# Expert layers of a mixture-of-experts tower: two tiles at a time, with the first layer's weights stationary

**Profiler page.** One profiled execution on the slowest core, in us unless ns is written; L12 is line 12 of the kernel. 1 busy time (PEld: TensorE's weight loads), 2 busy tenths in 40 slices (PEclk: granted clock), 3 DMA queues, 4 the chain that ended last, 5 costly groups with the idle time before them and its releaser, 6 DMA issues.

```text
span 218.1 us, 4452 instructions
## 1 busy us (share of the span) xinstructions
PE 203.5 (93%) x1239; PEld 175.5 (80%) x1242; DVE 130.9 (60%) x319; ACT 110.3 (51%) x198; POOL 90.5 (41%) x94
## 2 busy tenths in 40 slices
PE   7999999999999899989999999999999999999900
PEld 3578876877888788888999999999999999999900
DVE  1787886767799668885555554555445654554300
ACT  4687677978684715215454423545335453344400
POOL 0000899999723410506544422344322442202340
PEclk9999999999999799999999999999999999999975
DMA  6998980999997200003323213232123321122222
GB/s 176 340 340 319 419 331 3 319 348 387 373 202 129 75 27 0 26 1 57 66 48 44 28 27 48 48 48 24 27 45 48 48 34 23 16 24 27 24 24 24
DMA packets 16939, 25.18 MB, mean 115 GB/s; under 512 B 1600, under 2 KB 13120, under 8 KB 16800
## 3 DMA queue, kind: packets, MB, share of 16 engines
q1 hardware_dynamic: 12080, 18.99, 24.9%
q0 software_dynamic: 4704, 6.03, 17.7%
q10 hardware_dynamic: 144, 0.01, 0.0%
HBM read 20.31 MB, written 4.72 MB: 115 GB/s over the span
## 4 chain that ended last, share of the span: by engine, by line
PE 70%; DMA 8%; DVE 6%; issue 6%; ACT 3%; POOL 2%; SPq 1%; DVEq 0%; POOLq 0%; ACTq 0%
PE bank L1024 16%; PE bank L1025 16%; PE bank L1026 15%; PE bank L1298 6%; DMA out_rows<-y_w,scatter_idx 4%; DMA xg<-xn_rows,gather_idx 3%; PE bank L1051 2%; PE bank L1052 2%; PE bank L1046 2%; PE bank L1270 2%; DMA w_raw<-in_w 2%; PE bank L1144 2%; PE bank L1084 2%; ACT xn L441 1%; PE bank L1109 1%
## 5 line engine op out<-in xcount | busy, mean ns | idle before, releaser
L379 POOL DMA_INDIRECT out_rows<-y_w,scatter_idx x19 | 30.3, 1594 | 66.1 <-ACT y_w L548 59.5
L1024 PE MATMUL bank<-w2e_hi,hT_hi 128*128 x152 | 44.5, 293 | 0.2 <-issue 0.2
L954 DVE TENSOR_TENSOR hpre<-bank,be_bc 128x512 f32<-128x512 f32 x38 | 26.2, 691 | 28.4 <-PE bank L1026 27.1
L1026 PE MATMUL bank<-w2e_hi,hT_lo 128*128 x152 | 43.0, 283 | 0.0
L1025 PE MATMUL bank<-w2e_lo,hT_hi 128*128 x152 | 43.0, 283 | 0.0
L593 DVE TENSOR_TENSOR hT_lo<-hT_raw,hT_hi 128x512 fp32r<-128x512 f32 x38 | 26.2, 693 | 16.4 <-ACT hT_hi L541 16.4
L1024 PE MATMUL bank<-w1e_hi,xg_hi 128*128 x76 | 31.3, 411 | 0.1
L1025 PE MATMUL bank<-w1e_lo,xg_hi 128*128 x76 | 30.2, 398 | 0.0
L1026 PE MATMUL bank<-w1e_hi,xg_lo 128*128 x76 | 30.2, 397 | 0.0
L1024 PEld LDWEIGHTS bank<-w2e_hi,hT_hi 128*128 128x128 f32 x152 | 29.1, 192 | 0.3 <-issue 0.3
L1025 PEld LDWEIGHTS bank<-w2e_lo,hT_hi 128*128 128x128 f32 x152 | 29.2, 192 | 0.0
(11 more groups left out here) (197 smaller groups left out, 351.3 us busy)
## 6 DMA issues: line engine op xcount, KB each, us to landing
w1e_raw<-in_we SPq DMA_DIRECT2D x4, 1024.0 KB, 12.2
w2e_raw<-in_we SPq DMA_DIRECT2D x4, 1024.0 KB, 9.1
x_raw<-in_xT SPq DMA_DIRECT2D x12, 256.0 KB, 4.8
be_bc<-in_be SPq DMA_DIRECT2D x1, 2048.0 KB, 9.4
out_rows<-h SPq DMA_DIRECT2D x2, 512.0 KB, 7.7
xn_rows<-xn SPq DMA_DIRECT2D x2, 512.0 KB, 8.1
w2e_lo<-in_we POOLq DMA_DIRECT2D x2, 512.0 KB, 7.0
w_raw<-in_w SPq DMA_DIRECT2D x6, 128.0 KB, 4.5
```

Source lines behind the costliest of these rows:

```text
L379: nc.gpsimd.indirect_dma_start(out=out[:, :], out_offset=bass.IndirectOffsetOnAxis(ap=scatter_idx[:, j:j + 1], axis=0), in_=y_w[:, j % 2, ...
L954: V.tensor_tensor(hpre[:, par, n * 512:(n + 1) * 512], bank[4 + n][:, :], be1_bc[:, bass.ds(e, 1), n * 512:(n + 1) * 512].squeeze(1), ALU. ...
L1024: T.matmul(dst, st_hi, mv_hi, start=first, stop=False)
L1026: return T.matmul(dst, st_lo, mv_hi, start=False, stop=last)
```

**Timings so far.**

| | before |
|---|---|
| median of 3 runs | 221.36 us (219.59 to 221.83) |
| profiled execution, own time | 219.86 us |
| profiled execution, span | 218.1 us |
| granted TensorE clock, mean | 0.974 |
| PE busy | 203.5 us (93%) |
| PEld busy | 175.5 us (80%) |
| DVE busy | 130.9 us (60%) |
| ACT busy | 110.3 us (51%) |
| POOL busy | 90.5 us (41%) |

**Computes.**

```python
rh = gelu(x @ rW1 + rb1)                       # router, x is the layer-normed h, 1024 x 256
expert_weights, expert_indices = top_k(softmax(rh @ rW2 + rb2), 2)   # of E = 4 experts
combine_w = (one_hot(expert_indices) * expert_weights[..., None]).sum(axis=2)
out = 0
for e in range(4):                             # We1[e] 256 x 1024, We2[e] 1024 x 256
    hid = gelu((x * token_mask[..., e:e+1]) @ We1[e] + be1[e])
    out = out + (hid @ We2[e] + be2[e]) * combine_w[..., e:e+1]
h = h + out
```

**Patch.** The tiles fall into three groups: the first 4 (before: 5 by the formula) one at a time as before, then 6 pairs of tiles that share an expert, then 3 single tiles. The second routing is extended to place tiles so. For a pair, the expert's first-layer weights are copied into a fixed buffer (high part by ScalarE, low part by VectorE), and are the stationary side; the transposed rows of both tiles, 256 columns, move. The result stands transposed, so there are no hidden transposes; the bias is ScalarE's per-partition bias in one Gelu pass, and VectorE makes the rounded part by a copy and the low part by a subtraction. The weighted results have four buffers where there were two. The first gather is issued before VectorE goes on with the low parts of the second-layer weights; some of these roundings are moved. The loops are written out. Two warm-up matmuls are added. The cut leaves out the changes in the routing arithmetic, the semaphores and the constants.

```diff
-NA = -(-(TOPK * HT - E * (P - 1)) // P)
+NA = 4
 NAP = NA + NA % 2
 NT = NA + (TOPK * TOKENS - NA * P + E * (P - 1)) // P
+NS = 3
+NPAIR = (NT - NA - NS) // 2
+FIRST_S = NA + 2 * NPAIR
+NK = NA + NS
...
-    y_w = place("y_w", [2, D], 173.75)
+    y_w = [place(f"y_w{n}", [D], at) for n, at in enumerate((173.75, 174.75, 168.75, 169.75))]
...
+    xp = place("xp", [2, 2, D], 160.75)
+    xp_hi = place("xp_hi", [DC, 2 * P], 164.75, f32r)
+    xp_lo = place("xp_lo", [DC, 2 * P], 166.75, f32r)
+    w1s_hi = place("w1s_hi", [DC, HID], 179.75, f32r)
+    w1s_lo = place("w1s_lo", [DC, HID], 152.75, f32r)
+    pT_hi = place("pT_hi", [HC, 2 * P], 187.75, f32r)
+    pT_raw = place("pT_raw", [HC, 2 * P], 195.75)
+    pT_lo = place("pT_lo", [HC, 2 * P], 195.75, f32r)
...
+            def scatter(j):
+                if j >= 1:
+                    pool.wait_ge(scattered, 16 * j)
+                pool.wait_ge(yw_ok, j + 1)
+                nc.gpsimd.indirect_dma_start(
+                    out=out[:, :], out_offset=bass.IndirectOffsetOnAxis(ap=scatter_idx[:, j:j + 1], axis=0),
+                    in_=y_w[j % 4][:, :], in_offset=None, compute_op=ALU.add,
+                ).then_inc(scattered, 16)
...
             gather(0)
+            nc.gpsimd.memset(unused[:, 7:8], 0.0).then_inc(issued_ok, 1)
             gather(1)
...
-            gather(4)
             pool.wait_ge(idx_ok, 3)
             pool.wait_ge(xn_stored[1], 16)
+            gather(NA)
+            gather(NA + 1)
             pool.wait_ge(zero_stored, 16)
...
+            scatter(0)
+            gather(NA + 2)
+            gather(NA + 3)
+            for j in range(1, NA):
+                scatter(j)
+            for m in range(NPAIR):
+                for j in (NA + 2 * m, NA + 2 * m + 1):
+                    if j + 4 < NT:
+                        gather(j + 4)
+                scatter(NA + 2 * m)
+                scatter(NA + 2 * m + 1)
+            for j in range(FIRST_S, NT):
+                scatter(j)
             pool.wait_ge(scattered, 16 * NT)
...
-            w1e_high(3, 1)
+            w2e_high(1, 0)
             router(0)
             router(1)
-            w2e_high(1, 0)
+            w1e_high(3, 1)
...
+            def xp_high(m):
+                act.wait_ge(xpT_done, m + 1)
+                hi_part(xp_hi[:, :, :], bank[3][:, :].rearrange("p (c t) -> p c t", c=DC), xp_hi_ok)
+            def chosen_high(m):
+                e = act.value_load(e_of_tile[0:1, NA + 2 * m:NA + 2 * m + 1], min_val=0, max_val=E - 1)
+                if m == 0:
+                    act.wait_ge(hT_done, 2 * NA)
+                for b in range(4):
+                    if m >= 1:
+                        act.wait_ge(pair_up, 4 * (m - 1) + b + 1)
+                    q = slice(b * 2 * P, (b + 1) * 2 * P)
+                    hi_part(w1s_hi[:, :, q], bf(w1e_hi[:, bass.ds(e, 1), :, q].squeeze(1)), w1s_hi_ok)
+                return e
+            def pair_rows(m, e):
+                for b in range(4):
+                    act.wait_ge(pair_up, 4 * m + b + 1)
+                    if b == 0:
+                        act.wait_ge(down_done, NA + 2 * m)
+                    for c in range(2):
+                        ins = nc.scalar.activation(pT_raw[:, 2 * b + c, :], bank[4 + b][:, c * 2 * P:(c + 1) * 2 * P], ACT.Gelu,
+                                                   bias=be1_cols[:, bass.ds(e, 1), 2 * b + c:2 * b + c + 1].squeeze(1))
+                    ins.then_inc(pair_gelu, 1)
...
+                if j >= 4:
+                    act.wait_ge(scattered, 16 * (j - 3))
+                nc.scalar.activation(y_w[j % 4][:, :], y[:, j % 2, :], ACT.Copy, scale=slot_w[:, j:j + 1]).then_inc(yw_ok, 1)
...
-            xg_high(4, 0)
+            gelu(1)
+            gelu(2)
             act.wait_ge(idx_ok, 2)
-            weigh(0, 0, True)
-            gelu(2, 0, False)
-            weigh(1, 1, True)
-            with act.Fori(FULL.start, FULL.stop, 2) as i:
-                step(i, 0)
-                step(i + 1, 1)
-            for i in range(FULL.stop, NT + 2):
-                if i - 1 < NT:
-                    gelu(i - 1, (i - 1) % 2, False)
-                weigh(i - 2, i % 2, False)
+            weigh(0)
+            weigh(1)
+            gelu(3)
+            act.wait_ge(emap_ok, 1)
+            act.wait_ge(cols_in, 16)
+            xp_high(0)
+            e = chosen_high(0)
+            weigh(2)
+            weigh(3)
+            for m in range(NPAIR):
+                pair_rows(m, e)
+                if m + 1 < NPAIR:
+                    xp_high(m + 1)
+                    e = chosen_high(m + 1)
+                    weigh(NA + 2 * m)
+                    weigh(NA + 2 * m + 1)
+            xg_high(NA, 0)
+            weigh(FIRST_S - 2)
+            xg_high(NA + 1, 1)
+            weigh(FIRST_S - 1)
+            xg_high(NA + 2, 0)
+            gelu(NA)
+            gelu(NA + 1)
+            weigh(FIRST_S)
+            gelu(NA + 2)
+            weigh(FIRST_S + 1)
+            weigh(FIRST_S + 2)
...
+            w2e_low(1, 0, 1)
             project(4)
...
+            dve.wait_ge(issued_ok, 1)
             w2e_low(3, 0, 5)
             w2e_low(3, 1, 6)
...
+            def xp_low(m):
+                dve.wait_ge(xp_hi_ok, m + 1)
+                lo_part(xp_lo[:, :, :], bank[3][:, :].rearrange("p (c t) -> p c t", c=DC), xp_hi[:, :, :], xp_ok)
+            def chosen_low(m):
+                e = expert_of(NA + 2 * m)
+                if m == 0:
+                    dve.wait_ge(idx_ok, 3)
+                for b in range(4):
+                    if m >= 1:
+                        dve.wait_ge(pair_up, 4 * (m - 1) + b + 1)
+                    q = slice(b * 2 * P, (b + 1) * 2 * P)
+                    V.tensor_copy(w1s_lo[:, :, q], bf(w1e_lo[:, bass.ds(e, 1), :, q].squeeze(1))).then_inc(w1s_lo_ok, 1)
+                return e
+            def pair_split(m):
+                for b in range(4):
+                    dve.wait_ge(pair_gelu, 4 * m + b + 1)
+                    q = slice(2 * b, 2 * b + 2)
+                    V.tensor_copy(pT_hi[:, q, :], pT_raw[:, q, :]).then_inc(pair_hi_ok, 1)
+                    dve.wait_ge(pair_hi_ok, 4 * m + b + 1)
+                    lo_part(pT_lo[:, q, :], pT_raw[:, q, :], pT_hi[:, q, :], pair_lo_ok)
...
+            second_tiles()
+            e3 = expert_of(3)
+            evacuate(3, e3)
             second_map()
-            evacuate(3, 1, False, expert_of(3))
-            second_tiles()
-            xg_low(4, 0)
-            split(2, 0)
-            result(1, 1, True, e1)
-            with dve.Fori(FULL.start, FULL.stop, 2) as i:
-                step(i, 0)
-                step(i + 1, 1)
-            for i in range(FULL.stop, NT + 2):
-                if i < NT:
-                    evacuate(i, i % 2, False, expert_of(i))
-                if i - 1 < NT:
-                    split(i - 1, (i - 1) % 2)
-                result(i - 2, i % 2, False, expert_of(i - 2))
+            result(0, e0)
+            split(2)
+            dve.wait_ge(emap_ok, 1)
+            e = chosen_low(0)
+            result(1, e1)
+            split(3)
+            result(2, e2)
+            xp_low(0)
+            result(3, e3)
+            for m in range(NPAIR):
+                pair_split(m)
+                if m + 1 < NPAIR:
+                    xp_low(m + 1)
+                    following = chosen_low(m + 1)
+                    result(NA + 2 * m, e)
+                    result(NA + 2 * m + 1, e)
+                    e = following
+            xg_low(NA)
...
+            def pair_in(m):
+                j = NA + 2 * m
+                if m == 0:
+                    pe.wait_ge(xg_ok, NA)
+                else:
+                    pe.wait_ge(xp_ok, m)
+                for side in range(2):
+                    pe.wait_ge(gathered[(j + side) % 2], 16 * ((j + side) // 2 + 1))
+                    for c in range(DC):
+                        at = c * 2 * P + side * P
+                        ins = T.transpose(bank[3][:, at:at + P], xp[:, m % 2, side, c * P:(c + 1) * P], ident)
+                ins.then_inc(xpT_done, 1)
+            def pair_up_proj(m):
+                pe.wait_ge(xp_ok, m + 1)
+                for b in range(4):
+                    if m >= 1:
+                        pe.wait_ge(pair_gelu, 4 * (m - 1) + b + 1)
+                    elif b == 0:
+                        pe.wait_ge(hpre_ok, 2 * NA)
+                    elif b == 2:
+                        pe.wait_ge(gelu_ok, 2 * NA)
+                    pe.wait_ge(w1s_hi_ok, 4 * m + b + 1)
+                    pe.wait_ge(w1s_lo_ok, 4 * m + b + 1)
+                    for hc in (2 * b, 2 * b + 1):
+                        dst = bank[4 + b][:, hc % 2 * 2 * P:(hc % 2 + 1) * 2 * P]
+                        for c in range(DC):
+                            hs = slice(hc * P, (hc + 1) * P)
+                            ins = three(dst, w1s_hi[:, c, hs], w1s_lo[:, c, hs], xp_hi[:, c, :], xp_lo[:, c, :], c == 0, c == DC - 1)
```

(199 more changed lines are left out.)

156 lines of the change are left out of this document (82 added, 74 removed).

**Forecast.** TensorE was taken to set the pace of the expert layers; 219.9 - 8.7 (pairs) + 1.8 (chain) + 2 (seam) - 1.5 (front) = 213.5 us, range 207.5 to 219.5 us.

**Effect.** Faster: a run takes 3.2% less time than it did.

| | before | after |
|---|---|---|
| median of 5 runs | 219.59 us (219.20 to 221.83) | 216.80 us (212.74 to 220.51) |
| ratio after / before | | 0.968, 95% interval 0.9605 to 0.9754 |
| profiled execution, own time | 219.86 us | 220.51 us |
| its span | 218.1 us | 218.0 us |
| its mean granted clock | 0.974 | 0.955 |

The account below looks back on a forecast made before the run.

Parts of the forecast that it names:

- the main one: Expert layers, twelve of nineteen tiles: no hidden transposes, a pair about 12.0 us against 13.44, 8.7 us saved over six pairs.
- The second figure of the forecast: Whole kernel: 213.8 us, the forecast set beside the median instead of the profiled run.
- the other engines stay underneath: In a pair: VectorE near 9.5 us and ScalarE some 7 us, both under TensorE's 12.
- The allowance of 0.3 us per pair: Last first-layer bank to its low part: about 2.2 us, mostly covered; 1.8 us charged in all.
- The seam: Entry into the pairs: VectorE and ScalarE copy weights while tiles 2 and 3 finish; 2 us charged.
- The 1.5 us for the front: Ahead of the first tile: first gather issued alone, under 1.88 us, and warm-up matmuls, together 1.5 us back.
- The rival ending: In the pairs: VectorE's splits hold TensorE 2 us each, seam 4 us, near 224 us; slower given 0.08.

**Why the prediction was right, and where its terms were off.**

Faster was forecast, 213.5 us with a range of 207.5 to 219.5. The kernel took 216.8 us in the median of five runs, 212.74 and 213.96 us in the two with the highest clock, with a ratio of 0.968 to before by those two. The direction and the size at full clock are right. The size owes something to luck, since the terms beside the main one were off by up to 1.9 us each and nearly cancel. (The second figure of the forecast, 213.8 us beside the median, doesn't follow from its sum: 221.36 - 6.4 is 215.0.)

**The main cause: TensorE sets the pace of the expert layers, and does 96 transposes less.** The prediction took a pair of tiles from 13.44 to about 12.0 us, because eight transposes of the hidden rows per tile (0.79 us) fall away and 48 first-layer matmuls of 256 columns, 0.12 us apart, cost little more than 24 of 512 columns (5.76 against 5.50 us). Measured: 11.95 us, with TensorE busy all the time. Six pairs make 6 x (13.44 - 11.95) = 8.9 us, where 8.7 was forecast. With eight idle transposes per paired tile put back and nothing else changed, a pair took 13.68 us and the kernel 223.1 us against 219.1 us of the kernel before at the same clock. That shows that the gain is TensorE's.

**That the other engines stay underneath was right.** A pair has 7.36 us of VectorE and 6.94 us of ScalarE in 11.95. About 9.5 us had been allowed for VectorE, seven for ScalarE, with copies priced up to the 0.69 us of a subtraction. The copies take 0.43 us. The Trainium skill says in "VectorE: DVE Perf Modes", section "Mode 2×_2P — use both read ports for one tensor", that an operation with one tensor input from SBUF can run at twice the rate even in fp32, and one with two cannot; the 433 ns beside 692 ns here point the same way, short of the double. The allowance of 0.3 us per pair for the chain from the last bank to its low part, 1.8 us in all, was not needed: there is no gap in a pair.

**The seam was mis-sized.** For the entry from the single tiles into the pairs 2 us were charged. A mark behind the stretch in which the clock can fall is the second routing's table, which TensorE multiplies just ahead of that entry. The distance from it to the last scatter fell only from 116.02 to 111.04 us, 4.98 us, where the pairs alone give 8.9. So 3.9 us were given back around them. Two waits of TensorE for VectorE's low parts ahead of the first pair, 1.26 and 1.23 us, are most of it: VectorE copies weights and makes the expert map first, and ScalarE holds the fourth tile's Gelu behind a result that comes late. With another order of these operations and nothing else, the distance fell to 108.77 us, 2.27 us less. Of the rest, 1.7 us, a wait of 0.56 us was still left with that order, waits of 0.30 and 0.22 us show at the pairs' end, and 0.22 us is no loss: the fifth tile's input transposes, which were done ahead of the table before, come behind it now. The last 0.4 us no run separates.

**The 1.5 us for the front were not there.** The first gather issued alone and two warm-up matmuls were to bring 1.5 us. Put into the kernel before by themselves they gave 219.04 us against 219.10 at the same clock. The gather's issue did fall, from 1.88 to 1.09 us, but no time came from it. Taken out of the kernel after, they left the best execution 0.8 us slower, one reading against one, so a part of 1.5 us is not ruled out there. The table also comes earlier at full clock, by an estimate 1.4 us: take each kernel's distance from table to end in its profile (123.5 and 118.6 us) from its span at full clock (217.3 and 210.9). That puts the table of after at 92.3 us; the kernel after with two result buffers in place of four, profiled at full clock, had it at 92.99, so 0.8 us is as possible. About 0.8 us is the wait for and the transposing of the fifth tile's rows, which stood ahead of the table before (0.61 and 0.22 us); the prediction did not see it. So the 6.4 us between these two spans are 5.0 behind the table and 1.4 ahead of it. The misses, 1.8 us too much allowed for the pairs, 1.9 too little for the seam, up to 1.5 too much for the front, and the earlier table that was not foreseen, nearly cancel, and that is luck.

**What the sum left out is the clock.** The forecast counted only a small gain from two warm-up matmuls ahead of the first tile, and nothing for a fall of the clock. But the clock decides what one execution takes: after ran in 212.7 us at a mean clock of 0.982 and in 220.5 us at 0.955, 7.8 us apart, more than the change is worth. That is why the median is 3.3 us above the forecast. Seven more warm-up matmuls between the router's small products came with a full clock in six executions of six (214.15 to 214.82 us), at a price of 1.4 us on the table's time; without them, over after and three variants of it, it was full in 7 of 17.

**The rival ending**, slower because VectorE's splits hold TensorE 2 us in every pair, did not come: the splits end in time in every pair.

**What to carry to other kernels.**

When one engine is busy all the time of a stage, price a change by what it takes from that engine, and prove it by giving the work back as idle instructions that nobody waits for. A new form of the loop has seams: write down, for each engine, the order of its operations at the entry and ask which of them TensorE waits for next; here copies for later stood ahead of splits for now, and swapping them won 2.27 us from the mark to the last scatter, though only 0.3 to 1.3 us showed between the whole spans at full clock. Where the clock can fall ahead of the stage, measure from a mark behind it, and compare executions only at the same granted clock. Ask too whether some work changed sides of the mark.

**What the runs showed of the hardware.**

TensorE's granted clock fell from 2.4 to 1.2 GHz (0.5 in the rows) near 68 to 74 us in some executions and not in others of the same kernel. In the profile of after it fell at 68.8 us, after TensorE had been called busy for 1.93 of the 2 us to 68 and all of the 2 us before that, with the router's matmuls of 512 columns and, from 65.77 us, 16 products of four columns; it came back at 82.4. The kernel after with two result buffers ran the same instructions there and showed no fall in its profile, and after itself ran at a mean clock of 0.982 and of 0.955, so nothing in the program decides it alone. "Busy" in the profile's rows is no sign that the clock will stay: with seven more matmuls of 512 columns it stayed in six executions of six. The Trainium skill, "TensorE: Matmul & The Clock Gate", section "What's actually happening", has the two levels and says that activity of TensorE sets which is granted; the levels agree with the rows, and so do the six executions with more warm-up. That the clock fell while the profile called TensorE busy is not what one would expect from it. At half clock a first-layer matmul of 512 columns starts 0.43 us after the last one, at full clock 0.23.

VectorE's copy of a tile of 512 fp32 columns in SBUF, rounded on the way, took 0.43 us and its subtraction 0.69. The issue of the first gather on GpSimd took 1.09 us where VectorE was kept off its roundings and 1.88 us where it was not. The first gather's rows came at different times in kernels with the same code there: TensorE waited 1.15 us for them in one profile and not at all in another. The small transposes into an unused bank cost 0.108 us each (0.865 us per eight, (13.68 - 11.95) / 2), though their input was a constant and no one read the result.
